# Norms of queries and keys by 32-element rows, and one convolution tap on ScalarE

## What was changed

VectorE turns the sums of squares in 32x32 blocks, so that a token's sum for a head fills a row of 32 equal elements. Of each such row one element is kept: ScalarE's root and VectorE's reciprocal work on 128x32 elements instead of 128x1024. VectorE turns the result back with each element repeated 32 times, and multiplies as before. The tap of the newest token is made by ScalarE, as a second, scaled copy of the projection out of its bank; VectorE adds the other three taps to it. ScalarE copies the next block's projections ahead of the root, and VectorE turns the norms between its first and second tap.

```diff
+        nrm = lntmp[:, 0, 0:2 * L // C]
...
-        CONVC = 2 * 12
+        CONVC = 2 * 9
... TensorE
-                    pe.wait_ge(S("nrm_rt"), b + 1)
+                    if b >= 2:
+                        pe.wait_ge(S("nrm_rec"), 3 * (b - 2) + 1)
                     pe.wait_ge(S("nrm_sq"), b)
                     norm(b - 1, (b - 1) % 2, 0)
                     norm(b - 1, (b - 1) % 2, 1)
...
-                    pe.wait_ge(S("nrm_rt"), min(b + 2, NB + CREDIT))
+                    pe.wait_ge(S("nrm_rec"), 3 * (min(b, NB) - 1) + 1)
                     products(b - 2, b % 2, 0)
... ScalarE
             def conv_in(b, r):
-                act.wait_ge(S("conv_tap"), 12 * (b + 1))
+                act.wait_ge(S("conv_tap"), 9 * (b + 1))
+                if b >= 2:
+                    act.wait_ge(S("silu_done"), b - 1 + CREDIT)
                 for k in range(3):
                     act.wait_ge(S("conv_mm"), 3 * b + max(b - 2, 0) + (k + 1))
-                    op = act.activation(pads[:, r, k, 3:CW], pb[(2, 3, 6)[k]][:, :], ACT.Copy)
+                    act.activation(pads[:, r, k, 3:CW], pb[(2, 3, 6)[k]][:, :], ACT.Copy)
+                    op = act.activation(cacc[:, r, k, :], pb[(2, 3, 6)[k]][:, :], ACT.Copy, scale=col("cw", k * 4 + 3))
                 op.then_inc(S("conv_evac"), 1)
...
             def nrm_root(b, r):
-                act.wait_ge(S("nrm_done"), b + CREDIT)
-                for k in range(2):
-                    act.wait_ge(S("nrm_half"), 2 * b + (k + 1 + 2 * CREDIT))
-                    op = act.activation(rn[:, k * L:(k + 1) * L], pb[(7, 5)[k]][:, :], ACT.Sqrt, bias=eps6)
-                op.then_inc(S("nrm_rt"), 1)
+                act.wait_ge(S("nrm_rec"), 3 * b + 1)
+                act.activation(nrm, rn[:, 0:2 * L:C], ACT.Sqrt, bias=eps6).then_inc(S("nrm_rt"), 1)
...
             for b in range(NB + 2):
+                if b + 1 < NB:
+                    conv_in(b + 1, (b + 1) % 2)
                 if 1 <= b <= NB:
                     nrm_root(b - 1, (b - 1) % 2)
-                if b + 1 < NB:
-                    conv_in(b + 1, (b + 1) % 2)
... VectorE
-            def taps(b, r):
+            def taps(b, r, ks):
...
-                for k in range(4):
+                for k in ks:
                     for c3 in range(3):
                         tap, src, dst = col("cw", c3 * 4 + k), pads[:, r, c3, k:k + L], cacc[:, r, c3, :]
-                        if k == 0:
-                            op = dve.tensor_scalar(dst, src, tap, None, ALU.mult)
-                        else:
-                            dve.wait_ge(S("conv_tap"), 12 * b + (3 * (k - 1) + c3 + 1 + CONVC))
-                            op = dve.scalar_tensor_tensor(dst, src, tap, dst, ALU.mult, ALU.add)
-                        op.then_inc(S("conv_tap"), 1)
+                        if k > 0:
+                            dve.wait_ge(S("conv_tap"), 9 * b + (3 * (k - 1) + c3 + 1 + CONVC))
+                        dve.scalar_tensor_tensor(dst, src, tap, dst, ALU.mult, ALU.add).then_inc(S("conv_tap"), 1)
+
+            def nrm_turn(b):
+
+                dve.wait_ge(S("nrm_done"), b + CREDIT)
+                for k in range(2):
+                    dve.wait_ge(S("nrm_half"), 2 * b + (k + 1 + 2 * CREDIT))
+                    op = dve.transpose(rn[:, k * L:(k + 1) * L], pb[(7, 5)[k]][:, :])
+                op.then_inc(S("nrm_rec"), 1)
 
             def nrm_apply(b, r):
                 dve.wait_ge(S("nrm_rt"), b + 1 + CREDIT)
-                dve.reciprocal(rn, rn).then_inc(S("nrm_rec"), 1)
-                dve.wait_ge(S("nrm_rec"), b + 1)
+                dve.reciprocal(nrm, nrm).then_inc(S("nrm_rec"), 1)
+                dve.wait_ge(S("nrm_rec"), 3 * b + 2)
+                dve.transpose(rn, nrm.unsqueeze(2).to_broadcast([P, 2 * L // C, C])).then_inc(S("nrm_rec"), 1)
+                dve.wait_ge(S("nrm_rec"), 3 * b + 3)
                 dve.tensor_tensor(RK[:, seq(b, 2 * L)], RK[:, seq(b, 2 * L)], rn,
                                   ALU.mult).then_inc(S("nrm_done"), 1)
...
             for b in range(NB + 2):
                 if b < NB:
-                    taps(b, b % 2)
+                    taps(b, b % 2, (0,))
+                if 1 <= b <= NB:
+                    nrm_turn(b - 1)
+                if b < NB:
+                    taps(b, b % 2, (1, 2))
```

More of the change, by code:

```diff
@@ L1394, in conv_in @@
             def conv_in(b, r):
-                act.wait_ge(S("conv_tap"), 12 * (b + 1))
+                act.wait_ge(S("conv_tap"), 9 * (b + 1))
+                if b >= 2:
+                    act.wait_ge(S("silu_done"), b - 1 + CREDIT)
                 for k in range(3):
                     act.wait_ge(S("conv_mm"), 3 * b + max(b - 2, 0) + (k + 1))
-                    op = act.activation(pads[:, r, k, 3:CW], pb[(2, 3, 6)[k]][:, :], ACT.Copy)
+                    act.activation(pads[:, r, k, 3:CW], pb[(2, 3, 6)[k]][:, :], ACT.Copy)
+                    op = act.activation(cacc[:, r, k, :], pb[(2, 3, 6)[k]][:, :], ACT.Copy, scale=col("cw", k * 4 + 3))
                 op.then_inc(S("conv_evac"), 1)
             def conv_out(b, r):
-                act.wait_ge(S("conv_tap"), 12 * (b + 1) + CONVC)
+                act.wait_ge(S("conv_tap"), 9 * (b + 1) + CONVC)
                 items = bass.ds(b * NCH, NCH)
@@ L1792, in _ @@
             dve.wait_ge(S("silu_done"), NB + CREDIT)
-            dve.wait_ge(S("conv_tap"), 12 * NB + CONVC)
+            dve.wait_ge(S("conv_tap"), 9 * NB + CONVC)
             dve.wait_ge(S("gram_mm"), NB * TPB + CREDIT)
```

## What the kernel has to compute

```python
def _l2norm(x):
    return x * jax.lax.rsqrt(jnp.sum(x * x, -1, keepdims=True) + 1e-06)

q = jax.nn.silu(_causal_dwconv(hidden_states @ W_q, conv_w_q))   # 4 taps, depthwise
k = jax.nn.silu(_causal_dwconv(hidden_states @ W_k, conv_w_k))
v = jax.nn.silu(_causal_dwconv(hidden_states @ W_v, conv_w_v))
# 4 heads of 32 channels; inside _delta_rule_chunkwise:
q = _l2norm(q)
k = _l2norm(k)
att = jnp.where(tri, 0.0, -(kb @ jnp.swapaxes(k, -1, -2)))       # chunks of 32 tokens
```

## The kernel as it stood

| what | value |
|---|---|
| time, median of 3 runs | 1416.71 us (1416.36 to 1417.05) |
| profiled execution: its time / its span | 1416.21 us / 1414.4 us |
| TensorE busy over the span | 1146.4 us (81%) |
| VectorE busy | 1172.3 us (83%) |
| ScalarE busy | 840.5 us (59%) |
| GpSimd busy | 727.0 us (51%) |
| mean granted clock of TensorE | 0.907 |

### One profiled run, no edit

One profiled execution on the slowest core, in us unless ns is written; L12 is line 12 of the kernel. 1 busy time (PEld: TensorE's weight loads), 2 busy tenths in 40 slices (PEclk: granted clock), 3 DMA queues, 4 the chain that ended last, 5 costly groups with the idle time before them and its releaser, 6 DMA issues.

```text
span 1414.4 us, 21874 instructions
## 1 busy us (share of the span) xinstructions
PE 1146.4 (81%) x6730; PEld 900.7 (64%) x6730; DVE 1172.3 (83%) x2318; ACT 840.5 (59%) x1236; POOL 727.0 (51%) x472
## 2 busy tenths in 40 slices
PE   3989988877999999878667887878888778888773
PEld 1446557766899999445454664656676666666563
DVE  5299997799699999777754555999899999999995
ACT  2486774334444444566525455888787777877743
POOL 0046655201000000777510005999999999999994
PEclk9998896689999999998669998999999999999976
DMA  8003233747645552111210000000000000000002
GB/s 260 4 25 73 66 84 77 214 120 218 160 122 134 127 123 54 46 47 44 78 37 1 1 0 0 2 1 1 2 0 0 0 2 0 0 0 1 1 1 60
DMA packets 176396, 77.26 MB, mean 55 GB/s; under 512 B 111389, under 2 KB 166566, under 8 KB 175910
## 3 DMA queue, kind: packets, MB, share of 16 engines
q1 hardware_dynamic: 171802, 65.39, 18.1%
q0 software_dynamic: 4496, 10.76, 2.6%
HBM read 49.04 MB, written 27.07 MB: 54 GB/s over the span
## 4 chain that ended last, share of the span: by engine, by line
PE 31%; DVE 28%; issue 15%; POOL 13%; ACT 6%; DMA 2%; SPq 1%; DVEq 1%; POOLq 0%; ACTq 0%
DVE RF L1854 9%; POOL RW L439 7%; DVE RW L786 5%; PE bank L551 4%; POOL xs_d L959 3%; PE bank L538 3%; ACT bank L658 3%; PE bank L1167 2%; PE bank L1177 2%; PE bank L1276 2%; POOL RP L967 2%; DVE RP L760 2%; PE bank L481 2%; DMA RH<-xs_d 2%; PE bank L1078 2%
## 5 line engine op out<-in xcount | busy, mean ns | idle before, releaser
L439 POOL TENSOR_TENSOR RW<-RW 128x1024 f32<-128x1024 f32 x256 | 494.1, 1969 | 171.4 <-ACT RW L640 143.0
L786 DVE SCALAR_TENSOR_TENSOR RW<-RW,RP,bank 128x1024 f32<-128x1024 f32 x256 | 313.5, 1277 | 34.4 <-ACT bank L658 34.2
L658 ACT ACTIVATE bank<-RW 128x1024 f32<-128x1024 f32 x256 | 259.7, 1025 | 52.8 <-DVE RW L786 32.6
L551 PEld LDWEIGHTS bank<-con,RW 128*128 128x128 f32 x2048 | 238.0, 146 | 66.9 <-DVE RW L786 36.9
L551 PE MATMUL bank<-con,RW 128*128 128x128 f32 x2048 | 265.3, 282 | 16.5 <-DVE RW L786 11.4
L994 POOL DMA_INDIRECT RK<-ys_d,slot x64 | 70.2, 1096 | 236.9 <-DMA ys_d<-RH 212.6
L1854 DVE SCALAR_TENSOR_TENSOR RF<-RV,small,RF 128x512 f32<-128x512 f32 x208 | 156.1, 751 | 6.3
L538 PE MATMUL bank<-RK 128*128 128x128 f32 x512 | 86.7, 339 | 90.9 <-DVE RK L776 90.9
L538 PEld LDWEIGHTS bank<-RK 128*128 128x128 f32 x512 | 79.8, 245 | 114.9 <-issue 83.2
L1474 ACT ACTIVATE RH<-bank,eb 128x256 f32<-128x256 f32 x156 | 63.6, 472 | 42.4 <-PE bank L1167 29.4
L1167 PE MATMUL bank<-RH,RW 128*128 128x256 f32 x312 | 84.3, 418 | 0.0
(11 more groups left out here) (262 smaller groups left out, 2190.5 us busy)
## 6 DMA issues: line engine op xcount, KB each, us to landing
RW<-in_w SPq DMA_DIRECT2D x78, 256.0 KB, 3.1
xs_d<-RS SPq DMA_DIRECT2D x1, 4992.0 KB, 17.7
RH<-xs_d SPq DMA_DIRECT2D x39, 128.0 KB, 3.1
ys_d<-RH SPq DMA_DIRECT2D x39, 128.0 KB, 3.0
klv_d<-RA SPq DMA_DIRECT2D x8, 512.0 KB, 6.6
RH<-klv_d SPq DMA_DIRECT2D x16, 256.0 KB, 3.6
RA<-in_x SPq DMA_DIRECT2D x4, 512.0 KB, 6.1
klv_d<-RT SPq DMA_DIRECT2D x8, 256.0 KB, 3.5
```

The costliest lines, as they stand in the source:

```text
L439: pool.tensor_tensor(Z[:, h].rearrange("p (i j) -> p i j", i=NK), sim[:, q % 2, h, 0, :].unsqueeze(2).to_broadcast([P, NK, NK]), sim[:, q ...
L551: mm = pe.matmul(pb[2 + e // 4][:, (e % 4) * P:(e % 4 + 1) * P], Z[:, h, e * P:(e + 1) * P], ident, start=(h == 0 and e % 4 == 0), stop=(h ...
L658: act.activation(SG[:, h % RING, :], Z[:, h, :], ACT.Sigmoid).then_inc(S("sg_done"), 1)
L786: dve.scalar_tensor_tensor(Z[:, h, :], Z[:, h, :], t8[:, q % 2, h, 7:8], SG[:, h % RING, :], ALU.is_ge, ALU.mult).then_inc(S("mk_done"), 1)
```

## Expected

The prediction took VectorE to bound the first stage before the change and TensorE after it. About 14 us from seven blocks and 4 us from the drain, some 18 us, gave 1398 us, range 1385 to 1411 us.

## Timing with the edit

New time over old: 0.983, so faster.

The kernel takes 1393.12 us (median of 4 runs, 1388.75 to 1397.73) against 1416.76 us before: 23.6 us less, a ratio of 0.983 with a 95% interval of 0.980 to 0.986. The profiled execution took 1394.69 us, its span is 1392.9 us.

A forecast was written before the change was run, and what follows sets the result against it.

The forecast's parts named there:

- VectorE bounds the stage before: First stage before the change: VectorE is the bound, working 19.97 of 20 us, with TensorE at 18.25 us.
- VectorE's block falls to about 15 us: First stage: the long reciprocal and three taps leave VectorE, 3.1 us is added; its block falls from 22.0 us.
- TensorE becomes the bound, at some 20 us a block: First stage: 18.25 of 20 us busy means about 20 us of TensorE's work in a 22 us block.
- Two us less for each of seven blocks, 14 us: First stage: with TensorE as the bound, each of seven blocks shortens by about 2 us, 14 us in all.
- The drain is about 4 us shorter: End of the first stage: the last block's reciprocal stands in the pipeline's drain, so about 4 us more is saved.
- The total, 18 us: Whole kernel: 14 us from the blocks and about 4 us from the drain, which later stages were expected to keep.
- The tap on ScalarE as a saving of 3.5 us of VectorE's block: First stage: three taps at 1.16 us, 3.5 us in all, leave VectorE in each block.
- The way to the other side: First stage: TensorE waits for the turned norms, its clock falls, blocks grow 1 us, about 1425 us; slower given 0.06.

## Afterwards

### Why the prediction was right on the time, and which of its terms were mis-sized

The main cause of the measured outcome: VectorE bound the first stage at 21.98 us for each block, 6.53 us of it one reciprocal over 1024 elements a row; with that reduced to 32 elements, TensorE's own 17.69 us became the block's length. The norms alone, with the tap left on VectorE, bring the block to 17.80 us and the kernel to 1384.9 us. With TensorE's sums of squares made twice, each block grew by 1.71 us, to 19.40.

Point by point:

- *VectorE bounds the stage before.* Right: it was busy 43.89 of 43.96 us over two blocks.
- *VectorE's block falls to about 15 us.* The added terms held: transposes of 0.72 and 1.25 us, a reciprocal of 0.33. But its work fell further, to 12.70 us, because the taps fell by 5.8 us a block and not by 3.5: twelve took 11.9 us before, of which 4.6 us was VectorE held up beside GpSimd's multiplications, and in the steady blocks after the change nine take 6.1 us, with hardly a multiplication beside them. The prediction had no term for this.
- *TensorE becomes the bound, at some 20 us a block.* The bound was right, the size was not, and this is the step that failed: a block of TensorE's work is 17.69 us. The 20 us were scaled up by time, from 18.25 us busy in a 20 us stretch of 93 matmuls, but a block has 94.5 on average, so by count the same row gives 18.5 us (an estimate). The stretch lay in a block of 106 matmuls that followed one of 86 at a lower granted clock. The two blocks of the kernel before; the columns are the stretch, its length, then busy time and count of TensorE's matmuls, its weight loads, VectorE, ScalarE and GpSimd, the granted clock, the DMA share and GB/s:

```profile
158.95:180.93 21.98, 19.91 (x86) 13.22 (x86) 21.95 (x21) 15.71 (x23) 13.44 (x13) 0.84 0.33 73
180.93:202.92 21.99, 20.25 (x106) 13.78 (x107) 21.96 (x21) 15.70 (x23) 13.48 (x13) 1.00 0.33 72
```

  Over two whole blocks nearly the same matmuls stood as 40.94 us busy before, at a granted clock of 0.88, and 35.38 us after, at 1.00; 35.38 us at 0.88 would be 40.2 (an estimate), so the clock explains most of the difference. The Trainium skill, "Perfetto Trace Analysis", section "Identifying the Most-Contended Engine", states that the matmuls' busy share is not a good measure of how close TensorE is to its limit. In this trace it was not: 93% busy stood beside 20% of slack (17.69 of 21.98 us).
- *Two us less for each of seven blocks, 14 us.* From the second reciprocal to the seventh, five blocks gained 4.37 us each, 21.9 us in all (109.91 us before, 88.06 after).
- *The drain is about 4 us shorter.* The step into the last block shortened by 5.2 us (18.23 to 13.06 us), but from the last reciprocal to the substitution it took 35.6 us after and 34.6 before. TensorE had been the limit there already for the first 17.8 us, at a granted clock of 0.50, the lower of its levels (1.2 GHz), and VectorE's work behind it did not change; after the change a wait of 0.92 us for a transfer stands at its end.
- *The total, 18 us.* The first two reciprocals lie 24.40 us apart after and 22.00 before, which lost 2.4; in a second profiled execution of the same kernel, at full clock, they lie 19.09 us apart. With 1.0 us gained ahead of them the stage gained 1.0 - 2.4 + 21.9 + 5.2 - 1.0 = 24.7 us, the 24.6 seen at the start of the substitution. Of these, 21.5 us are left at the end in the profiled executions, 23.6 in the medians. The mis-sized block and the losses at both ends partly cancelled; that 1398 came so near 1393 is in part luck.
- *The tap on ScalarE as a saving of 3.5 us of VectorE's block.* Moved alone it shortened the block by 1.18 us, to 20.80, and the kernel to 1405.5 us. The price of 1.16 us a tap was read beside GpSimd's multiplications; three such taps take 1.27 us without them, and the 4.6 us that those add stayed on the nine taps that remain. On top of the norms it took 0.11 us off a block and nothing off the time: with both parts the kernel takes 1393 to 1394 us, 9 us more than with the norms alone. Those 9 us lie behind the stage, from the start of the substitution to the end, where the same 5798 matmuls run in 1139.7 us at a granted clock of 0.91 with the whole change, and in 1133.4 and 1125.8 us at 0.92 and 0.93 with the norms alone. What lowers the clock was not settled: with ScalarE's copies added to the norms the kernel takes 1389.5 us, with as many one-column copies 1389.4 us, between the two.
- *The way to the other side, that the hand-over of the norms between VectorE and ScalarE holds TensorE up and its clock falls.* It did not come: over two blocks of the steady part TensorE has no gap, at full clock.

### What to carry to other kernels

Before a bound engine is relieved, size the next one over several whole periods, by the count of its instructions and at full clock: one block here held 86 matmuls and the next 106, and a granted clock of 0.88 made 35.38 us of work stand as 40.94. Read the price of an instruction where nothing runs beside it as well as where something does; three taps stood as 3.30 us, and taking them away gave 1.18. When two parts of a change relieve the same engine, time each alone: the first may already bring the next bound to light, and the second then buys nothing. A value that stands in 32 equal copies is worth turning into a row before an expensive instruction, as long as the turning (here 2.7 us) costs less than the instruction it shortens (6.2 us).

### What the runs showed of the hardware

- The same twelve taps of 128x512 on VectorE took 7.3 us without GpSimd's multiplications beside them and 11.9 us with four; nine taps took 6.04 and 10.65 us, so the 4.6 us stayed when three taps went. GpSimd's multiplications in turn took 1382 ns on average in the whole change and 1625 ns with more of VectorE's taps beside them. VectorE's "full" blocks of 21.98 us were partly this.
- Once TensorE is the bound, its granted clock shows in the time. In two executions of the whole change the interval between the first two reciprocals held 107 and 106 matmuls, and took 24.40 us at a granted clock of 0.79 and 19.09 us at 1.00 (the columns are the stretch, its length, TensorE's matmuls, its weight loads, VectorE, ScalarE, GpSimd, granted clock, DMA share, GB/s):

```profile
91.99:116.39 24.40, 24.30 (x107) 17.40 (x107) 12.72 (x22) 18.83 (x27) 15.85 (x15) 0.79 0.10 30
```

```profile
92.52:111.61 19.09, 19.09 (x106) 13.46 (x105) 16.26 (x22) 18.02 (x26) 16.19 (x15) 1.00 0.12 39
```

In both, TensorE waits 1.7 to 1.8 us for ScalarE near 92 us. In the first its matmuls then run at half speed until about 104 us, in the second at full speed throughout; nothing in the kernel differs between the two.
- From the start of the substitution to the end, the same 5798 matmuls took 1139.7 us at a granted clock of 0.91 with the whole change and 1125.8 us at 0.93 with the norms alone, with TensorE busy for 917.8 and 905.5 us. The 9 us between the two kernels go along with the clock; why one was granted less is not shown.
